# The softmax of the next row block issued later, and router logits in two PSUM banks

### Which function is being tuned?

```python
q, k, v = ln(x) @ Wq, ln(x) @ Wk, ln(x) @ Wv
scores = where(causal, q @ k.T, -inf)
x = x + softmax(scores / sqrt(1024)) @ v

y = ln(x)
shared = (silu(y @ sg.T) * (y @ su.T)) @ sd.T
probs = sigmoid(y @ router_w.T + routing_bias)      # 8 experts
w = top-2 of probs, divided by their sum
combined = sum_e w[:, e] * ((silu(y @ gate_w[e]) * (y @ up_w[e])) @ down_w[e])
out = x + shared + combined
```

### What does the change do?

In the attention loop the call of `emit_softmax(qi + 1)` moves from the head of the iteration to behind `emit_ptpv(qi)`. In the router the logits of tile `tt` go to psE or psF in turn instead of always to psE, and each bank is waited for by itself.

```diff
     for qi in range(NTT):
-        if qi + 1 < NTT:
-            emit_softmax(qi + 1)
         if qi + 2 < NTT:
             emit_scores(qi + 2)
         tok_pv = emit_ptpv(qi)
+        if qi + 1 < NTT:
+            emit_softmax(qi + 1)
         pv = emit_epilogue(qi, tok_pv)
         ln_stats(qi, v_pre=pv)
...
     bwait("tensor", psE)
-    logit_prev = 0
+    bwait("tensor", psF)
     for tt in range(NTT):
-        if logit_prev:
-            wait("tensor", vA, logit_prev)
+        lb = (psE, psF)[tt % 2]
+        bwait("tensor", lb)
         tok = 0
         for hc in range(NHC):
-            tok = inc("tensor", lambda e, tt=tt, hc=hc: e.matmul(
-                psE[:, 0:NE], XQ[:, hc, tt * 128:(tt + 1) * 128], rwTs[:, hc, :],
+            tok = inc("tensor", lambda e, tt=tt, hc=hc, lb=lb: e.matmul(
+                lb[:, 0:NE], XQ[:, hc, tt * 128:(tt + 1) * 128], rwTs[:, hc, :],
                 start=(hc == 0), stop=(hc == NHC - 1)), tMM)
         wait("vector", tMM, tok)
         if tt == 0:
             wait("vector", dWc, t_rbias)
-        logit_prev = inc("vector", lambda e, tt=tt: e.tensor_tensor(
-            lgt[:, tt, :], psE[:, 0:NE], rbias[:, :], op=ALU.add), vA)
-    bset(psE, vA, logit_prev)
-    wait("scalar", vA, logit_prev)
+        lev = inc("vector", lambda e, tt=tt, lb=lb: e.tensor_tensor(
+            lgt[:, tt, :], lb[:, 0:NE], rbias[:, :], op=ALU.add), vA)
+        bset(lb, vA, lev)
+    wait("scalar", vA, lev)
```

### What does the profiler show before the change?

One profiled execution on the slowest core, in us unless ns is written; L12 is line 12 of the kernel. 1 busy time (PEld: TensorE's weight loads), 2 busy tenths in 40 slices (PEclk: granted clock), 3 DMA queues, 4 the chain that ended last, 5 costly groups with the idle time before them and its releaser, 6 DMA issues.

```text
span 3590.4 us, 40929 instructions; the slowest of 8 cores (3580.4 to 3590.4 us)
## 1 busy us (share of the span) xinstructions
PE 3363.0 (94%) x15960; PEld 1551.2 (43%) x15960; DVE 752.0 (21%) x1195; ACT 563.0 (16%) x1068; POOL 285.6 (8%) x336
## 2 busy tenths in 40 slices
PE   2797677999999999999999999999999999999999
PEld 1364333444444444444444444444444444444444
DVE  3003323111121212122212122221212122222222
ACT  4333431110101010101011010101010101111010
POOL 0000000100101010101001000101010101001000
PEclk9898888999999999999999999999999999999999
DMA  6012004634735292538255543725292637246442
GB/s 142 7 18 24 1 1 61 80 47 48 101 40 63 31 119 34 71 45 108 29 66 73 69 48 47 106 36 71 27 127 26 81 47 95 36 59 88 89 71 59
DMA packets 327625, 214.54 MB, mean 60 GB/s; under 512 B 6928, under 2 KB 301840, under 8 KB 327440
## 3 DMA queue, kind: packets, MB, share of 16 engines
q0 software_dynamic: 323024, 195.14, 43.5%
q1 hardware_dynamic: 4416, 16.78, 1.4%
HBM read 398.63 MB, written 8.39 MB: 113 GB/s over the span
## 4 chain that ended last, share of the span: by engine, by line
PE 90%; DMA 3%; DVE 3%; issue 3%; ACT 2%; DVEq 0%; POOL 0%; ACTq 0%; SPq 0%; POOLq 0%
PE psE L693 14%; PE psF L693 14%; PE psA L640 13%; PE psC L650 13%; PE psD L650 13%; PE psB L640 13%; DMA R<-x 1%; PE psC L478 1%; DMA WBUF<-uw 1%; PE psD L478 1%; DMA WBUF<-suwT 1%; DVE R L494 1%; PE psA L382 1%; PE psA L280 1%; DVE lst L197 1%
## 5 line engine op out<-in xcount | busy, mean ns | idle before, releaser
L640 PE MATMUL psA<-XQ,WBUF 128*128 128x512 bf16 x2304 | 547.2, 380 | 10.5 <-DVE KBUF L672 6.9
L650 PE MATMUL psC<-XQ,WBUF 128*128 128x512 bf16 x2304 | 545.3, 380 | 0.0
L640 PE MATMUL psB<-XQ,WBUF 128*128 128x512 bf16 x2304 | 544.3, 379 | 0.0
L650 PE MATMUL psD<-XQ,WBUF 128*128 128x512 bf16 x2304 | 544.3, 379 | 0.0
L693 PE MATMUL psE<-VBUF,KBUF 128*128 128x512 bf16 x2304 | 520.7, 379 | 20.5 <-DVE KBUF L672 20.5
L693 PE MATMUL psF<-VBUF,KBUF 128*128 128x512 bf16 x2304 | 520.8, 379 | 0.0
L663 ACT ACTIVATE gscr<-psA 128x512 bf16<-128x512 f32 x288 | 172.0, 597 | 1795.0 <-PE psA L640 1556.2
L672 DVE TENSOR_TENSOR KBUF<-gscr,psC 128x512 bf16<-128x512 bf16 x288 | 198.2, 688 | 804.9 <-PE psC L650 737.4
L672 DVE TENSOR_TENSOR KBUF<-gscr,psD 128x512 bf16<-128x512 bf16 x288 | 198.2, 688 | 792.5 <-PE psD L650 776.9
L693 PEld LDWEIGHTS psE<-VBUF,KBUF 128*128 128x128 bf16 x2304 | 224.1, 98 | 296.5 <-issue 28.8
L640 PEld LDWEIGHTS psA<-XQ,WBUF 128*128 128x128 bf16 x2304 | 224.9, 98 | 287.3 <-issue 20.6
(11 more groups left out here) (134 smaller groups left out, 1084.3 us busy)
## 6 DMA issues: line engine op xcount, KB each, us to landing
WBUF<-gw POOLq DMA_DIRECT2D x128, 512.0 KB, 8.0
WBUF<-uw POOLq DMA_DIRECT2D x128, 512.0 KB, 10.0
VBUF<-dw POOLq DMA_DIRECT2D x32, 1024.0 KB, 16.6
R<-x SPq DMA_DIRECT2D x4, 2048.0 KB, 23.5
WBUF<-sgwT POOLq DMA_DIRECT2D x16, 512.0 KB, 8.7
WBUF<-suwT POOLq DMA_DIRECT2D x16, 512.0 KB, 10.5
out<-R SPq DMA_DIRECT2D x16, 512.0 KB, 2.6
VBUF<-sdwT POOLq DMA_DIRECT2D x4, 1024.0 KB, 17.9
```

Source lines behind the costliest of these rows:

```text
L640: ts=ts, gb=gb, tbase=tbase: e.matmul(gb[:, :], wgrp[:, pp, 0, hc, ic * 128:(ic + 1) * 128], XQ[:, hc, tbase + ts * 512: tbase + (ts + 1) ...
L650: ts=ts, ub=ub, tbase=tbase: e.matmul(ub[:, :], wgrp[:, pp, 1, hc, ic * 128:(ic + 1) * 128], XQ[:, hc, tbase + ts * 512: tbase + (ts + 1) ...
```

### What were the times without the change?

| quantity | value |
|---|---|
| median of 3 runs | 3592.47 us (3591.82 to 4187.79) |
| profiled execution | 3591.98 us |
| its span on the slowest core | 3590.4 us |
| TensorE busy | 3363.0 us (94%) |
| VectorE busy | 752.0 us (21%) |
| ScalarE busy | 563.0 us (16%) |
| mean granted TensorE clock | 0.977 |
| TensorE busy, 300 to 540 us (attention loop, 12 stretches of 20 us) | 166 us of 240 |
| granted clock in that time | 0.83 in nine stretches, 0.74, 0.79 and 0.78 in the others |

### What happened to the run time?

The kernel now needs 1.2% less time.

The changed kernel takes 3548.99 us (median of 8 runs) against 3592.59 us for the kernel before, measured beside it. The ratio is 0.9877, with a 95% interval of 0.9864 to 0.9890: 44 us or 1.2% less.

The account below looks back on a forecast made before the run. The prediction took TensorE to set the pace in the attention stage while waiting for ScalarE. Savings of 26 us (wait), 6 us (router) and 7 us (clock) sum to 39 us, 1.1%, giving 3553 us, range 3528 to 3572 us.

Parts of the forecast that it names:

- The mechanism: Attention loop: the next row block's exponential precedes the cast TensorE awaits; moved behind the copies, it should be free.
- The wait, predicted as 26 us: Attention loop: fifteen moved exponentials, each with some 0.45 us of ScalarE gap, all leave TensorE's wait, about 26 us.
- The clock, predicted as 7 us: Attention loop: with waits near 2.9 us TensorE's drop to 1.2 GHz may stay away in some iterations, about 7 us.
- a possible 30: Attention loop: us in all that the lower clock behind TensorE's waits might give back; about 7 us counted.
- The router, predicted as 6 us: Router logits: two banks take about 0.4 us of waiting for VectorE out of each of 16 tiles, 6 us.
- The feared counter-effect: Attention loop: late bias puts the exponential before the square every iteration, nothing won, another gap of some 2 us; 3616 us.
- it stayed small: Whole kernel: little more than 39 us, 1.1%, to be had, since the untouched feed-forward stages are five sixths of the time.

### Why was the prediction right?

The forecast was 3553 us (3528 to 3572 us) as the sum of three savings: 26 us of ScalarE's time taken out of TensorE's wait, 6 us in the router, 7 us of clock. Measured were 3548.99 us, and 44 us instead of 39 us. The mechanism was as forecast; of the terms, the wait came out 3 us smaller and the clock 7 us larger, so the errors partly cancelled. That much of the closeness of the sum is luck.

**The main cause: the exponential stood on ScalarE in front of the casts that free TensorE's score banks.** ScalarE, 16% busy in the whole kernel and 39% in the loop, held TensorE up, because its instructions run in the order of the program and the long one stood in front of the short one that TensorE waited for. Moving the softmax alone took the loop from 255.1 to 217.7 us, just as in the full change. Moving only the exponential, with its VectorE half left in place, took it to 215.3 us; putting one more exponential of the same width in front of the casts brought it from 217.7 back to 241.2 us, with 11.9 us more in the waits for the casts where 12.4 us of exponential had been put in front of them.

**The wait, predicted as 26 us, was 23.2 us.** The step was that each of the fifteen moved exponentials leaves TensorE's wait in full, together with ScalarE's gap before it (0.45 us assumed). In the eight iterations with a third chunk of scores it held: the waits for the casts fell by 16.0 us, where the estimate has 15.8. For the other seven the estimate has about 10 us, and TensorE's waits for the copies of the transposed probabilities did fall by 9.4 us (21.0 to 11.6). But 2.2 us came back one step earlier, in front of the first transposes of the probabilities, where TensorE waited 16.2 instead of 14.4 us for the layer-norm copies and once 0.4 us for VectorE. In one iteration these two waits went from 2.16 + 2.25 to 2.73 + 1.04 us. Why the layer-norm copies came later there was not tested.

**The clock, predicted as 7 us, was the mis-sized term.** The 7 us of "a possible 30" were a guess, not worked out from rows. TensorE was busy with the loop's matmuls for 159.5 us instead of 173.7 us, 14.1 us less, with the granted clock at 0.88 instead of 0.81. Before, on core 5, the third chunk ran at the lower of the two levels (1.2 GHz) after seven of the eight waits of 4.29 to 5.13 us, and in part after the other; 512 columns took 3.57 us where the chunks in front of the wait took 1.89 us. After, with waits of 2.79 us, it ran at the upper level (2.4 GHz) in three of eight iterations on core 5; in the other five it was slower in whole or in part (the three of them with 512 columns took 2.62 to 3.10 us). That the idle time is the cause was shown by filling it: matmuls whose result nobody uses, put into the long wait of the old order, took 17.1 us out of the loop although the time from the second chunk to the third stayed as long (5.13 us in one of them). The same filling in the changed order took out another 7.2 us, so some 10 of the 14.1 us arose behind these eight waits; where in the loop the rest arose was not traced. The Trainium skill, in "TensorE: Matmul & The Clock Gate", section "Part 1: The HAM clock gate", puts it the same way: "the default state is throttled, and activity releases the throttle". The 3.57 us behind the long waits, against 1.89 us once they were filled, agree.

**The router, predicted as 6 us, was 6.3 us.** The step was to take out about 0.4 us of wait per tile. One bank made each tile of eight short matmuls wait about 0.47 us for VectorE; with two banks a pair of tiles fits into 0.83 us, and the stage took 6.3 instead of 12.7 us. With the two banks alone the kernel was 0.18% faster (interval 0.07 to 0.29%), 6.5 us (interval 2.5 to 10.4), so there is no sign that the top-2 arithmetic behind it gave any of it back.

**The feared counter-effect did not come.** It was that the exponential, now behind VectorE's handling of the new scores, would get its bias late and land in front of the layer-norm square. In the late iterations it ran without waiting and ended before the square's input was ready; ScalarE still idled 3.27 us there. Only in some early, short iterations did it wait (0.4 to 1.9 us), and in those ScalarE still idled 2.6 to 4.2 us before the next square. Leaving maximum and bias at the head of the iteration took another 2.4 us out of the loop, too little to tell apart in the whole kernel (ratio 0.9872 against 0.9877, intervals of 0.2%).

**And it stayed small** because the feed-forward stages, 3020 to 3028 us, were not touched and did not change.

### What carries over to other kernels?

When an engine runs in order, look at what stands in its queue in front of the short instruction that the bottleneck waits for, and put long work that is needed much later behind it, into a stretch where that engine idles anyway; its busy share over the whole kernel tells nothing of this. Price a wait of TensorE at its length plus what the matmuls behind it lose to the lower clock: here the second part was 14 us beside 23 us. An estimate of "length of the instruction plus the gap before it" was good for the wait directly behind the moved instruction (16.0 us against 15.8, and 9.4 against about 10); what it missed was that another wait of the same engine, for another piece of work in the same queue, grew by 2.2 us.

### What was not expected of the hardware?

- Matmuls that compute nothing of use made the kernel faster: 18 of them in each of eight waits took the loop from 255.1 to 238.0 us, and 11 in each of the shortened waits from 217.7 to 210.5 us. The timed gain of the first on the whole kernel was smaller, 0.9971 (0.9956 to 0.9986), 10 us on the slowest core and 14.6 us on the mean of the cores.
- Waits of one and the same length, 2.79 us, did not have one and the same effect on the clock. The chunk of 512 columns behind them took 1.89 us in two iterations of core 5 and 2.62, 3.06 and 3.10 us in three others, while after the waits of 4.71 us and more in the kernel before it took 3.57 us every time. It was not chance: on all eight cores the same five of the eight chunks were slow, and on core 4 also a sixth (3.18 us), whose loop took 218.9 us. What decides whether the clock falls after such a wait, no run here shows.
